# Last tile of a layer in an order of its own, layers written out, and square sums per group of heads

## The diff under test

The clamped square sums (`n2c`) get a buffer for each of the two groups of heads, and DVE's wait before it writes one goes one group further back. The loops over the layers become Python loops, so each layer is its own code on every engine. The closing tile gets functions of its own on ScalarE and TensorE: the two copies of shifted sums are made in the tile before, both are transposed early, and the transposes, weighings and projections after them stand in another order. The second transpose and copy of normalised sums come in the close of the layer, and DVE's first norm statistics come ahead of a head output.

```diff
@@ -113,7 +113,7 @@
         xs_lo = sb("xs_lo", [C, 2, P], f32r)
 
         n2 = sb("n2", [P, 2, 8, 2])
-        n2c = sb("n2c", [P, 2, 8])
+        n2c = sb("n2c", [P, 2, 2, 8])
         rn0 = sb("rn0", [P, 2, 2 * 8])
         rn = sb("rn", [P, 2 * 8])
         rn_a, rn_b, rn_c, rn_z = (sb(n, [P, 2 * 8]) for n in ("rn_a", "rn_b", "rn_c", "rn_z"))
@@ -237,10 +237,8 @@
 
         def layers(eng, layer):
 
-            layer(0, False)
-            with eng.Fori(1, DEPTH - 1) as l:
-                layer(l, False)
-            layer(DEPTH - 1, True)
+            for l in range(DEPTH):
+                layer(l, l == DEPTH - 1)
 
 
 
@@ -396,7 +394,7 @@
             def refine(t, g, seeds):
 
 
-                s2, K = n2c[:, :, :].rearrange("p r h -> p (r h)"), (t * 2 + g) * 8
+                s2, K = n2c[:, g, :, :].rearrange("p r h -> p (r h)"), (t * 2 + g) * 8
                 eng.wait_ge(seeded, seeds)
                 nc.gpsimd.tensor_tensor(rn_a[:, :], s2, rn0[:, g, :], ALU.mult).then_inc(refined, 1)
                 eng.wait_ge(refined, K + 1)
@@ -442,7 +440,7 @@
                     r, Q = j % 2, t * 4 + j
                     eng.wait_ge(n2c_ready, Q + 1)
                     at_least(eng, w_ready, Q - 1)
-                    nc.gpsimd.tensor_tensor(rn[:, r * 8:r * 8 + 8], n2c[:, r, :], half_neg[:, 0:8], ALU.pow).then_inc(refined, 4)
+                    nc.gpsimd.tensor_tensor(rn[:, r * 8:r * 8 + 8], n2c[:, j // 2, r, :], half_neg[:, 0:8], ALU.pow).then_inc(refined, 4)
                     rotary_sum(t, j)
                     rotated(t, j, True)
 
@@ -514,9 +512,8 @@
                             rest(l + 1, k)
                 if not last:
                     rotate_first((l + 1) * TILES)
-            with eng.Fori(0, DEPTH - 1) as l:
-                layer(l, False)
-            layer(DEPTH - 1, True)
+            for l in range(DEPTH):
+                layer(l, l == DEPTH - 1)
             for g in range(SUPERS):
                 pow_norm(3, g)
 
@@ -624,7 +621,7 @@
             def seed(t, g):
                 eng.wait_ge(n2c_ready, t * 4 + (2 * g + 2))
                 at_least(eng, refined, (t * 2 + g) * 8 - 8)
-                nc.scalar.activation(rn0[:, g, :], n2c[:, :, :].rearrange("p r h -> p (r h)").bitcast(mybir.dt.int32), ACT.Exp,
+                nc.scalar.activation(rn0[:, g, :], n2c[:, g, :, :].rearrange("p r h -> p (r h)").bitcast(mybir.dt.int32), ACT.Exp,
                                      scale=LOG_SCALE, bias=log_bias[:, 0:1]).then_inc(seeded, 1)
 
             def values(t, p, j):
@@ -710,10 +707,11 @@
                 t0 = l * TILES
 
                 def tile(t, n, p, opening, closing):
+                    if closing:
+                        return tile_closing(t, p)
+                    before_closing = isinstance(n, int) and n == TILES - 2
                     exps(t, p, 0, 0)
-                    if closing:
-                        shifted(l, 0)
-                    elif not opening:
+                    if not opening:
                         values(t + 1, 1 - p, 0)
                     exps(t, p, 0, 1)
                     if opening:
@@ -725,40 +723,43 @@
                         values(t + 1, 1 - p, 0)
                     else:
                         heads_out_T(t - 1, 0, 6)
-                    if closing:
-                        shifted(l, 1)
-                    else:
-                        square(t + 1, 3)
-                        values(t + 1, 1 - p, 1)
+                    square(t + 1, 3)
+                    values(t + 1, 1 - p, 1)
                     if not opening:
                         heads_out_T(t - 1, 1, 4)
                     if exists(n, 3):
                         copy_input(n + 3, 1 - p)
                     probs_out(t, 0, 6)
-                    if not closing:
-                        seed(t + 1, 1)
+                    seed(t + 1, 1)
                     exps(t, p, 1, 0)
                     if exists(n, 2):
                         square(t + 2, 0)
-                    if not closing:
-                        heads_T(t + 1, 1 - p, 0, 4)
+                    heads_T(t + 1, 1 - p, 0, 4)
                     exps(t, p, 1, 1)
-                    if closing:
-                        normed_T(0)
-                    else:
-                        heads_T(t + 1, 1 - p, 1, 6)
+                    heads_T(t + 1, 1 - p, 1, 6)
                     if exists(n, 2):
                         square(t + 2, 1)
-                    if not closing:
-                        heads_T(t + 1, 1 - p, 2, 6)
+                    if before_closing:
+                        shifted(l, 0)
+                    heads_T(t + 1, 1 - p, 2, 6)
                     probs_out(t, 1, 4)
-                    if closing:
-                        normed_T(1)
                     if exists(n, 2):
                         square(t + 2, 2)
                         seed(t + 2, 0)
-                    if not closing:
-                        heads_T(t + 1, 1 - p, 3, 4)
+                    if before_closing:
+                        shifted(l, 1)
+                    heads_T(t + 1, 1 - p, 3, 4)
+
+                def tile_closing(t, p):
+                    exps(t, p, 0, 0)
+                    exps(t, p, 0, 1)
+                    heads_out_T(t - 1, 0, 6)
+                    probs_out(t, 0, 4)
+                    heads_out_T(t - 1, 1, 6)
+                    exps(t, p, 1, 0)
+                    normed_T(0)
+                    exps(t, p, 1, 1)
+                    probs_out(t, 1, 4)
 
                 def normed_T(s):
 
@@ -783,6 +784,7 @@
                 def close(t, n, p):
                     gate(0, 0)
                     heads_out_T(t, 0, 4)
+                    normed_T(1)
                     heads_out_T(t, 1, 6)
                 tiles(eng, tile, close, t0)
 
@@ -958,8 +960,8 @@
                                                                      ).to_broadcast([P, 8, D // 2]), ALU.mult)
                 last.then_inc(pj_dve, 1)
                 eng.wait_ge(n2_ready, Q + 1)
-                at_least(eng, refined, (t * 2 + j // 2) * 8)
-                nc.vector.tensor_reduce(n2c[:, r, :], n2[:, r, :, :], AX.X, ALU.max).then_inc(n2c_ready, 1)
+                at_least(eng, refined, (t * 2 + j // 2) * 8 - 8)
+                nc.vector.tensor_reduce(n2c[:, j // 2, r, :], n2[:, r, :, :], AX.X, ALU.max).then_inc(n2c_ready, 1)
 
             for g in range(SUPERS):
                 eng.wait_ge(x_in[g], 16)
@@ -1101,17 +1103,18 @@
                         rotary(t + 1, n + 1, 1)
                     if not closing:
                         rotary(t + 1, n + 1, 2)
+                    if closing:
+                        norm_stats(0)
                     if not opening:
                         heads_out(t - 1, 1 - p, 1)
                     if closing:
-                        norm_stats(0)
+                        norm(0)
                     else:
                         rotary(t + 1, n + 1, 3)
                     maxima(t, p, 1)
                     if not opening:
                         residual(t - 1, n - 1)
                     if closing:
-                        norm(0)
                         norm_stats(1)
                     else:
                         copy_prev(t + 1, n + 1, 1 - p)
@@ -1435,6 +1438,9 @@
 
                 def transpose_normed(s):
                     eng.wait_ge(f_xn, l * SUPERS + s + 1)
+                    if s == 0:
+
+                        eng.wait_ge(ot_evac, t0 * 2 + 2 * TILES - 2)
                     for j in range(SUPER):
                         last = nc.tensor.transpose(T2[:, j * P:(j + 1) * P], xn[:, j, :], idf[:, :])
                     last.then_inc(f_t2, 1)
@@ -1465,36 +1471,29 @@
                     last.then_inc(f_down, 1)
 
                 def tile(t, n, p, opening, closing):
+                    if closing:
+                        return tile_closing(t, n, p)
 
                     scores(t, n, p, 0)
                     if opening:
                         eng.wait_ge(tp_free, t * 4 + 1)
                         transpose_heads(t, 2, 6)
-                    if not closing:
-                        project(t + 1, 1 - p, 2)
+                    project(t + 1, 1 - p, 2)
                     if opening:
                         eng.wait_ge(tp_free, t * 4 + 2)
                     else:
                         eng.wait_ge(pt_evac, t * 2)
                     transpose_heads(t, 3, 4)
-                    if closing:
-                        eng.wait_ge(pj_act, t * 6 + 6)
-                        eng.wait_ge(pj_dve, t * 4 + 4)
-                        transpose_in(0)
-                    else:
-                        project(t + 1, 1 - p, 3)
+                    project(t + 1, 1 - p, 3)
                     if not opening:
                         eng.wait_ge(tp_free, t * 4 + 3)
                         transpose_out(t - 1, 0, 6)
                         weigh_values(t - 1, 1 - p, 1)
-                    if not closing:
```

(65 more changed lines are left out.)

## The computation

```python
def attn_layer(x, Wqkv, qs, ksc, Wo):          # HEADS = 16, DIM_HEAD = 64, WINDOW = 32
    q, k, v = jnp.split(x @ Wqkv, 3, -1)       # 128 -> 3 * 1024
    q = l2norm(q) * qs                         # t / max(norm(t), 1e-12), per head
    k = l2norm(k) * ksc
    q = q * cos * scale + rotate_half(q) * sin * scale
    k = k * cos * inv + rotate_half(k) * sin * inv
    return local_attention(q, k, v) @ Wo       # each block of 32 sees itself and the block before

def ffn_layer(x, g, bln, W1, b1, W2, b2):      # DIM_INNER = 341
    xn = (x - mu) / jnp.sqrt(var + 1e-05) * g + bln
    a, gate = jnp.split(xn @ W1 + b1, 2, -1)
    return a * jax.nn.gelu(gate, approximate=False) @ W2 + b2

for i in range(6):                             # shift_tokens: half of the channels one token later
    x = attn_layer(shift_tokens(x), Wqkv[i], q_scale[i], k_scale[i], Wo[i]) + x
    x = ffn_layer(shift_tokens(x), ln_g[i], ln_b[i], W1[i], b1[i], W2[i], b2[i]) + x
```

## The kernel as it stood

| what | value |
|---|---|
| runs | 2006.5, 2012.51, 2006.48 us; median 2006.5 us |
| the profiled execution's own time | 2015.42 us, span 2013.6 us |
| TensorE matmul (PE), weight load (PEld) | 1786.9 us (89%), 1334.6 us (66%) |
| VectorE (DVE) | 1462.8 us (73%) |
| ScalarE (ACT) | 1497.1 us (74%) |
| GpSimd (POOL) | 1401.8 us (70%) |
| granted TensorE clock, mean | 0.959 of full speed |
| chain that ended last | issue 28%, POOL 27%, PE 23%, ACT 5%, DVE 4% |

### Profiler output for the unedited kernel

One profiled execution on the slowest core, in us unless ns is written; L12 is line 12 of the kernel. 1 busy time (PEld: TensorE's weight loads), 2 busy tenths in 40 slices (PEclk: granted clock), 3 DMA queues, 4 the chain that ended last, 5 costly groups with the idle time before them and its releaser, 6 DMA issues.

```text
span 2013.6 us, 93986 instructions
## 1 busy us (share of the span) xinstructions
PE 1786.9 (89%) x33712; PEld 1334.6 (66%) x33712; DVE 1462.8 (73%) x4213; ACT 1497.1 (74%) x5600; POOL 1401.8 (70%) x2347
## 2 busy tenths in 40 slices
PE   7996999978999977999977999978999979999977
PEld 4665777755777754777754777764777764677763
DVE  5786887857887856888846888846788856778856
ACT  5884888865888864888864888864888875888862
POOL 4326888856888855888855888855888856888841
PEclk9996999989999999999988999989999989999989
DMA  3002322312223212322312232212323211223210
GB/s 126 13 13 64 76 65 68 78 36 82 69 66 76 68 36 77 75 64 67 77 39 68 72 75 63 68 43 52 89 67 79 65 47 36 73 69 75 64 44 22
DMA packets 135291, 126.20 MB, mean 63 GB/s; under 512 B 18096, under 2 KB 133136, under 8 KB 134160
## 3 DMA queue, kind: packets, MB, share of 16 engines
q1 hardware_dynamic: 135056, 123.06, 23.8%
HBM read 19.85 MB, written 1.05 MB: 10 GB/s over the span
## 4 chain that ended last, share of the span: by engine, by line
issue 28%; POOL 27%; PE 23%; ACT 5%; DVE 4%; POOLq 3%; DVEq 0%; ACTq 0%
POOL tsum L394 8%; POOL w_nat L423 6%; PE bank L1379 3%; ACT prob L605 3%; PE bank L1451 2%; PE bank L1453 2%; PE bank L1317 2%; PE bank L1365 2%; PE bank L1464 2%; POOL rn L445 2%; POOL rn_a L409 2%; PE bank L1344 1%; POOL rn L416 1%; POOL rn_z L407 1%; POOL rn_b L411 1%
## 5 line engine op out<-in xcount | busy, mean ns | idle before, releaser
L394 POOL TENSOR_TENSOR tsum<-tc_,ts_ 128x512 f32<-128x512 f32 x384 | 490.1, 1277 | 130.6 <-DVE ts_ L954 107.6
L605 ACT ACTIVATE prob<-bank,nmax 128x64 f32<-128x64 f32 x1536 | 463.4, 329 | 42.7 <-DVE nmax L903 42.4
L423 POOL TENSOR_TENSOR w_nat<-tsum,rn 128x512 f32<-128x512 f32 x384 | 397.6, 1045 | 19.6 <-POOL tsum L394 5.3
L622 ACT ACTIVATE nat<-bank 128x512 f32<-128x512 f32 x384 | 238.5, 623 | 189.5 <-PE bank L1360 186.0
L605 ACT ACTIVATION_READ_ACCUMULATOR prob<-bank,nmax 128x1 f32 x1536 | 343.1, 223 | 0.0
L1358 PE MATMUL bank<-w_hi,xs 128*128 128x512 f32 x576 | 280.1, 486 | 53.0 <-DVE ts_ L954 50.5
L945 DVE TENSOR_REDUCE n<-nat 128x8 f32<-128x512 f32 x384 | 261.8, 682 | 89.1 <-ACT nat L622 86.0
L954 DVE TENSOR_TENSOR ts_<-bank,ropeL 128x256 f32<-128x256 f32 x768 | 285.5, 413 | 0.0
L949 DVE TENSOR_TENSOR tc_<-bank,ropeL 128x512 f32<-128x512 f32 x384 | 261.1, 680 | 0.0
L1365 PE MATMUL bank<-idf,w_nat 128*128 128x128 f32 x1536 | 239.5, 279 | 8.8 <-POOL w_nat L423 7.0
L1360 PE MATMUL bank<-w_hi,xs_lo 128*128 128x512 f32 x576 | 231.5, 402 | 0.0
(11 more groups left out here) (137 smaller groups left out, 3505.8 us busy)
## 6 DMA issues: line engine op xcount, KB each, us to landing
vspace<-v_nat SPq DMA_DIRECT2D x576, 128.0 KB
vspace<-v_nat SPq DMA_DIRECT2D x382, 64.0 KB, 2.0
nat<-w_qkv SPq DMA_DIRECT2D x5, 1536.0 KB, 7.0
wo<-w_o SPq DMA_DIRECT2D x6, 512.0 KB, 4.0
w<-w SPq DMA_DIRECT2D x6, 341.0 KB
shared<-w_qkv SPq DMA_DIRECT2D x1, 1536.0 KB, 10.2
w<-w SPq DMA_DIRECT2D x6, 192.0 KB
x_nat<-x SPq DMA_DIRECT2D x4, 256.0 KB, 3.9
```

The source lines that it names most:

```text
L394: nc.gpsimd.tensor_tensor(tsum[:, r, :], tc_[:, r, :], ts_[:, r, :], ALU.add).then_inc(sum_ready, 1)
L423: nc.gpsimd.tensor_tensor(w_nat[:, r, :].rearrange("p (h d) -> p h d", d=D), tsum[:, r, :].rearrange("p (h d) -> p h d", d=D), rn[:, r * 8 ...
L605: last = nc.scalar.activation(probs[:, slot * SEEN:(slot + 1) * SEEN], SB[b][:, i * SEEN:(i + 1) * SEEN], ACT.Exp, bias=nmax[:, p, 8 * G + ...
L622: nc.scalar.activation(sq[:, j % 2, :], PJ[QK_AT[j] % 2][:, :], ACT.Square).then_inc(pj_act, 1)
```

## Expected

It took no engine alone to bound a tile of about 15.2 us: GpSimd almost full, the rest a ring through DVE, TensorE and ScalarE. Terms of 34, 28 and 30 us sum to 92: 2006.5 - 92 = 1914 us, range 1880 to 1950.

## Measured

The kernel now needs 4.6% less time.

The changed kernel takes 1915.36 us (median of 4 runs, 1913.35 to 1918.69) against 2007.18 us (4 runs, 2006.48 to 2012.51): a ratio of 0.9539, 95% interval 0.9517 to 0.9560, or 91.8 us less.

A forecast was written before the change was run, and what follows sets the result against it.

The forecast's parts named there:

- three terms: Second buffer 34 us, layers written out 28 us, closing tile 30 us; together 92 us off 2006.5 us.
- The three places: Buffer per group for clamped square sums in the tiles, loop jumps at layer entries, and the closing tile.
- the close: Closing tile: copies a tile ahead, earlier projecting and weighing save some 5 us; 30 us in six layers, least certain term.
- The second buffer: Tiles: a buffer per group for clamped square sums gains 0.4 us for each of 84 tiles, 34 us.
- the wait that stands at TensorE: TensorE's wait for the head output, 47.6 us in 92 waits, 0.52 us each; taken as what the path can gain.
- DVE's own: DVE's wait before the small reduction until GpSimd has refined the group before: 87.0 us in 92 waits, 0.95 us each.
- The layers written out: Layer entries: TensorE no longer jumps back to the loop's top, three times 9.3 us, 28 us.
- The 9.3 us: Cost of one jump, read from layer entry to layer entry: 298.2 us without a jump, 307.5 us with one.
- The way to the other side: Written-out code not there yet: a 7.39 us stop at four places in four layers, 118 us, 2033 us; slower 0.03.

## Looking back

### Why the prediction was right, and where it was off

**The time.** The prices of single changes below are differences of ratios, each to the kernel before on the same chip, times 2007.2 us; stages are read from the traces. The sum of three terms, 92 us, gave 1914 us; 91.8 us and 1915.4 us were measured. The three places were right, but that the sum agrees to a microsecond is in part luck. In the two profiled executions, 96.6 us apart by stages, the close gave 12.5 us more than its term, the tiles 4.9 us and the entries 1.0 us less than theirs, and stages that weren't in the sum gave back 2.0 us; and these two executions lie 4.9 us further apart than the medians do.

**Main cause.** Most of the gain comes from shorter stops of TensorE at the ends of the layers, and from the slow matmuls behind them. The close, from the closing tile's first scores to ScalarE's load of the Gelu table, gave 42.5 us of the span, the entry into the next layer 27.0 us, and the 84 tiles in between 29.1 us (spans of 2013.6 and 1916.9 us). Within the close, the copies of shifted sums, made a tile ahead by ScalarE, are three quarters of it: with the copies alone put back the closes grew by 31.7 us and the kernel took 1950.6 us, and with the copies alone moved ahead in a kernel that keeps the old closing tile, but has the two buffers and the layers written out, the closes shrank by the same 31.7 us and the time went from 1954.1 to 1922.6 us.

**The step that was mis-sized: the close, said to shorten by 5 us a layer, less up to 1 us for the tile ahead.** It shortened by 7.1 us a layer, 5.3 by the copies and 1.9 by the order (the last by the stages of the traces alone, as the run times of the two orders, 6 us apart, are within noise). The prediction started from a wait of 3.02 us and the slow matmuls behind it, but gave both together too little. Its sum also took 5 us for each of six layers, 30 us, so the 1 us for the tile ahead is not in it. The copies take 2.6 us, their stop costs 5.3 us in a close, and TensorE's busy time in one alone grows by 2.4 us (11.4 to 13.8) as its granted clock falls from 0.94 to 0.79 (closing stretch of layer 2). How much of those 2.4 us lies on the path wasn't separated. The delay of the tile ahead does not show: from its first scores to the closing tile's it takes 14.7 us, with the copies or without. As a whole the close's term is 37 us by run (old closing tile put back: 1954.1 us) against the 30 us forecast.

**The second buffer, forecast at 0.4 us a tile, 34 us in all.** The two traces give 0.35 us a tile, 29.1 us; with the single buffer put back the kernel took 1953.0 us, 35 us more. Taking the wait that stands at TensorE (0.52 us a time) as the bound, and not DVE's own (0.95 us), was right in size: TensorE's wait for the head output, 47.6 us before, is gone, and it was 42.1 us with the single buffer put back. GpSimd was called almost full in the tiles; it was busy for 83% of a stretch there and TensorE for 94%, so TensorE was the fullest engine, and is busy for 96% now. The rest of DVE's 0.95 us turned into another wait: DVE now stands 193.2 us for ScalarE's squares, 86.0 us before, as a DVE that is ready sooner meets a ScalarE and a TensorE that aren't.

**The layers written out, forecast at 3 x 9.3 = 28 us.** By run time the term held: with TensorE alone looping over the layers the kernel took 1944.8 us, 28 us more, good to about 6 us. By stages it is smaller. The five entries gave 27.0 us, but 3.7 of them came back with the single buffer; entries and opening tiles together took 171.1 us before and 149.1 us with the single buffer and the layers written out, so the loops cost 22.0 us there, and 19.8 us with TensorE alone looping. The 9.3 us were the difference of two whole layers of the kernel before; an entry with a jump took only 7.5 us more than one without (15.3 against 7.8 us), and the rest lay mainly in a longer close and feed-forward of the second of these layers. The prediction charged it all to TensorE's jump, and that holds only while TensorE loops: with every other engine looping and TensorE written out the kernel took 1928.1 us, 11 us more, and VectorE stopped at its own loop's top, for 2.13 and 1.03 us at the entry of layer 3. The prices don't add up, as the shorter stops hide behind the longest.

No run shows what an engine does in such a stop. The Trainium skill, "Advanced Engine Details and Errata", section "ISA Cache", gives TensorE 128 KB of cached instructions, 256 to a line of 16 KB. By that page an estimate: scores and weighing alone are 24576 matmuls in 96 tiles, 256 a tile, and each has its weight load, so the eight tiles written out in a layer are at least 4096 instructions, 256 KB, and the top of the loop would no longer be there when the jump comes. The traces agree so far as that TensorE stops for "issue" (7.33 to 7.39 us) only where it goes back over a whole layer, three times, and never in the loop over pairs of tiles; the size itself was not tried, so this cause of the stop is argued and not shown.

**The way to the other side: code written out that isn't there yet.** That would have been one more stop of 7.39 us at each of 16 places, 2033 us in all, and would have shown as new waits of TensorE for "issue"; the longest of these ahead of a matmul is now 0.6 us, and layers 1 to 4 take 288.1 to 288.5 us each. Straight-line code costs nothing here that can be seen.

**What the sum left out.** Opening tiles +1.7 us and feed-forwards +3.1 us. One part of the latter is work moved over the mark: the second copy of normalised sums on ScalarE lies 4.1 us behind the start of the Gelu table's load now (1003.94 against 999.80) and lay 0.8 us ahead of it (1044.19 against 1044.98).

### What to carry to other kernels

Look for the few places in a layer where the pipeline is emptied or refilled, and price a stop of TensorE there by more than its idle time: behind waits of 2.12 and 3.02 us the granted clock was 0.50 here, and copies of 2.6 us on ScalarE that TensorE waited for cost 5.3 us a time. A small piece of work that TensorE will wait for belongs into the stage ahead, into another engine's gaps; here it was free, as the tile ahead took 14.7 us with it or without. Where a loop's body is long, compare the entry of an iteration behind the jump with one behind straight code, and expect that taking away the longest stop uncovers the next engine's.

### What was not expected of the hardware

A jump back over a whole layer stopped VectorE too, not TensorE alone (no such stop shows on ScalarE or GpSimd), and in two pieces. With TensorE alone looping, and with all but TensorE looping, they were 4.33 and 2.69 us on TensorE (4.41 and 2.86, 4.26 and 2.59 at the next two) and 2.13 and 1.03 us on VectorE (2.26 and 0.56, 2.10 and 0.37 at the other two). In the kernel before, with all engines looping, TensorE's stop read 7.39 us in one piece.
